# An attention kernel on eight cores: each step's matmuls regrouped by the kind of TensorE tile

## What was changed

`max_pair` is split into `max_base` (64-row tiles) and `max_rel` (32-column tiles), and `exp_unit` into `exp_scores` (two turns of 64-row tiles; a far unit does all of it in the first turn) and `exp_rel` (whole tiles). A step now issues: the first turn of scores, the base of the maxima, the second turn of scores, then the unit's whole-tile relative matmuls and the events of the finished tile, then the relative part of the maxima, the `row`, and the values. Before, a step was: the maxima whole, `row`, the exponent unit whole, values, events. The work of the other engines and their order are as before, and no matmul is added or dropped. The release of a near unit to ScalarE stands at the end of `exp_rel`; the two banks of the maxima are released to VectorE at the end of `max_rel`.

```diff
@@ -321,13 +321,15 @@
                         what, n = before
                         pe.wait_ge(a_free if what == "max" else w_free, n + 1)
 
-                def max_pair(p):
-
-                    order = []
-                    for n, s in enumerate((1, 0)):
-                        bank, before = PLAN["max", 2 * p + n]
-                        order.append((s, bank))
-                        wait_bank(before)
+                def max_order(p):
+
+                    return [(s, PLAN["max", 2 * p + n][0]) for n, s in enumerate((1, 0))]
+
+                def max_base(p):
+
+                    order = max_order(p)
+                    for n in range(2):
+                        wait_bank(PLAN["max", 2 * p + n][1])
                     if p % GC == 0 and p > 0:
                         pe.wait_ge(c_bqp, 2 * (p // GC))
                     c1 = min(L, GQ * p + RBEG)
@@ -338,7 +340,11 @@
                                 w = bd[rows64, p].rearrange("p b h j -> p (b h j)")
                                 nc.tensor.matmul(ps[:, bank, k0:k1], w, kh[rows64, off + k0:off + k1], start=(k0 == 0), stop=True,
                                                  skip_group_check=True, tile_position=(64 * s, 0))
-                    for s, bank in order:
+
+                def max_rel(p):
+
+                    c1 = min(L, GQ * p + RBEG)
+                    for s, bank in max_order(p):
                         for b in range(GQ // J):
                             q0 = GQ * p + J * b
                             k0 = max(0, q0 - LEFT)
@@ -350,20 +356,31 @@
 
                 n_turn = [0]
 
-                def exp_unit(i):
+                def near(i):
+
+                    c, rt = i // LT, i % LT
+                    return [q for q in range(CH * c, CH * c + CH, J) if in_band(rt, q, J)]
+
+                def exp_banks(i):
+
+                    return [ps_b[:, 2 * (i % 2) + n].rearrange("p (h q) -> p h q", q=BQ) for n in range(2)]
+
+                def exp_scores(i, turn):
+
                     c, rt = i // LT, i % LT
                     lt = c * CH // P
                     k0 = RTILE * (rt - 1) if rt > lt else TL + P * rt
-                    y0 = YL + P * rt + YROFF if rt > lt else P * rt + YOFF
-                    if i >= 2:
-                        pe.wait_ge(e_done, i - 1)
-                    if i == 1:
-                        pe.wait_ge(a_free, last_user((B0 + 2, B0 + 3), NPAIR) + 1)
-                    if rt == 0:
-                        pe.wait_ge(d_m[c % 2], 16 * 2 * (c // 2 + 1))
                     q0, bank = CH * c, 2 * (i % 2)
-                    blocks = [q for q in range(q0, q0 + CH, J) if in_band(rt, q, J)]
-                    if not blocks:
+                    if turn == 0:
+                        if i >= 2:
+                            pe.wait_ge(e_done, i - 1)
+                        if i == 1:
+                            pe.wait_ge(a_free, last_user((B0 + 2, B0 + 3), NPAIR) + 1)
+                        if rt == 0:
+                            pe.wait_ge(d_m[c % 2], 16 * 2 * (c // 2 + 1))
+                    if not near(i):
+                        if turn:
+                            return
 
                         for s in range(4):
                             for g in range(2):
@@ -371,27 +388,32 @@
                                 m = nc.tensor.matmul(ps_b[:, bank + g, 2 * CH * s:2 * CH * (s + 1)].rearrange("p (r q) -> p r q", r=2),
                                                      kst[rows64, s, k0:k0 + P], qbd[rows64, s, :, q0:q0 + CH],
                                                      start=(s == 0), stop=True, skip_group_check=True, tile_position=(64 * g, 0))
-                    else:
-
-                        banks = [ps_b[:, bank + n].rearrange("p (h q) -> p h q", q=BQ) for n in range(2)]
+                        m.then_inc(b_full, 1)
+                        return
+                    if turn:
+
+                        pe.wait_ge(h_turn, n_turn[0])
+                    for s in range(4):
+                        for g in range(2):
+                            n = (g + turn) % 2
+                            rows64, h = slice(64 * g, 64 * g + 64), 8 * g + 2 * s
+                            m = nc.tensor.matmul(exp_banks(i)[n][:, h:h + 2], kst[rows64, s, k0:k0 + P], qbd[rows64, s, :, q0 + BQ * n:q0 + BQ * (n + 1)],
+                                                 start=(turn == 0 and s == 0), stop=True, skip_group_check=True, tile_position=(64 * g, 0))
+                    if not turn:
                         n_turn[0] += 1
-                        for turn in range(2):
-                            if turn:
-
-                                pe.wait_ge(h_turn, n_turn[0])
-                            for s in range(4):
-                                for g in range(2):
-                                    n = (g + turn) % 2
-                                    rows64, h = slice(64 * g, 64 * g + 64), 8 * g + 2 * s
-                                    m = nc.tensor.matmul(banks[n][:, h:h + 2], kst[rows64, s, k0:k0 + P], qbd[rows64, s, :, q0 + BQ * n:q0 + BQ * (n + 1)],
-                                                         start=(turn == 0 and s == 0), stop=True, skip_group_check=True, tile_position=(64 * g, 0))
-                            if not turn:
-                                m.then_inc(h_turn, 1)
-                            for q in blocks[turn * len(blocks) // 2:(turn + 1) * len(blocks) // 2]:
-                                n, at = (q - q0) // BQ, q % BQ
-                                m = nc.tensor.matmul(banks[n][:, :, at:at + J], toep[:, y0 - q:y0 - q + P], bq3[:, q // J],
-                                                     start=False, stop=True, skip_group_check=True)
-                    m.then_inc(b_full, 1)
+                        m.then_inc(h_turn, 1)
+
+                def exp_rel(i):
+
+                    c, rt = i // LT, i % LT
+                    lt, q0 = c * CH // P, CH * c
+                    y0 = YL + P * rt + YROFF if rt > lt else P * rt + YOFF
+                    for q in near(i):
+                        n, at = (q - q0) // BQ, q % BQ
+                        m = nc.tensor.matmul(exp_banks(i)[n][:, :, at:at + J], toep[:, y0 - q:y0 - q + P], bq3[:, q // J],
+                                             start=False, stop=True, skip_group_check=True)
+                        if q == near(i)[-1]:
+                            m.then_inc(b_full, 1)
 
                 def values(lt, rt):
                     if rt == 0:
@@ -494,31 +516,40 @@
                         pe.wait_ge(c_kl, 2)
                     if k == 2:
                         pe.wait_ge(c_bqc, 4)
-                    if k < NPAIR:
-                        max_pair(k)
-                        if row_chunk(k) is not None and k < NPAIR - 1:
-                            row(row_chunk(k))
-                    if k == 2:
-                        for n in range(LT):
-                            m = nc.tensor.matmul(ps_b[:, 0, n * P:(n + 1) * P], xT[:, n * P:(n + 1) * P], lw[:, L_WV:L_WV + H],
-                                                 start=(n == 0), stop=True, skip_group_check=True)
-                        m.then_inc(v_full, 1)
                     i = k - AHEAD
                     if i == 0:
                         pe.wait_ge(d_kst, 16 * 6)
                         pe.wait_ge(d_qbd, 16 * NQDMA)
                         pe.wait_ge(c_v, 1)
                         pe.wait_ge(c_po, 1)
+
                     if 0 <= i < NEXP:
-                        exp_unit(i)
-                    i -= LT + 1
-                    if 0 <= i < NEXP and i % (2 * LT) < LT:
-                        values(i // (2 * LT), i % (2 * LT))
+                        exp_scores(i, 0)
+                    if k < NPAIR:
+                        max_base(k)
+                    if 0 <= i < NEXP:
+                        exp_scores(i, 1)
+
+                    if 0 <= i < NEXP and near(i):
+                        exp_rel(i)
+                    for step, what, n in EVENTS:
+                        if step == k:
+                            event(what, n)
+
+                    if k < NPAIR:
+                        max_rel(k)
+                        if row_chunk(k) is not None and k < NPAIR - 1:
+                            row(row_chunk(k))
+                    j = i - (LT + 1)
+                    if 0 <= j < NEXP and j % (2 * LT) < LT:
+                        values(j // (2 * LT), j % (2 * LT))
                     if k == NPAIR - 1:
                         row(NCH - 1)
-                    for step, what, i in EVENTS:
-                        if step == k:
-                            event(what, i)
+                    if k == 2:
+                        for n in range(LT):
+                            m = nc.tensor.matmul(ps_b[:, 0, n * P:(n + 1) * P], xT[:, n * P:(n + 1) * P], lw[:, L_WV:L_WV + H],
```

(2 more changed lines are left out.)

## The program it belongs to

```python
xn = layernorm(x)
q, k, v = (proj(xn, W, b) for W, b in ...)            # (B, 16, L, 8)
attn = einsum('bhld,bhrd->bhlr', q, k) * scale
dist = clip(arange(L)[None, :] - arange(L)[:, None], -64, 8) + 64
rel = einsum('bhld,lrd->bhlr', q, dist_emb[dist]) * scale
attn = softmax(attn + rel)
out = einsum('bhlr,bhrd->bhld', attn, v) @ Wo.T + bo
return x + out + ffn(xn)                               # a small MLP per feature
```

## Baseline

| | before |
|---|---|
| device time, median of three | 102.97 us (102.74 to 103.15) |
| the profiled execution | 102.97 us |
| its span, slowest core | 101.4 us (cores 98.5 to 101.4) |
| TensorE matmul busy | 74.9 us, 74% of the span |
| VectorE busy | 59.0 us, 58% |
| ScalarE busy | 54.3 us, 54% |
| chain that ended last | PE 57%, VectorE 18%, issue 9%, DMA 6%, ScalarE 6% |
| granted TensorE clock in stretch 31.4 to 42.2 us | 0.57 |
| granted clock, 42.2 to 83.0 us | 1.00 |

### Its profile

The page is one execution under the profiler, slowest core; times in us unless marked ns, Lnnn a source line. Parts: engine busy times, 40 slices in busy tenths (PEclk is TensorE's granted clock), DMA queues, the critical chain, the costliest instruction groups (busy, mean ns, idle before and its releaser), DMA issues.

```text
span 101.4 us, 4038 instructions; the slowest of 8 cores (98.5 to 101.4 us)
## 1 busy us (share of the span) xinstructions
PE 74.9 (74%) x1644; PEld 48.9 (48%) x1644; DVE 59.0 (58%) x127; ACT 54.3 (54%) x75; POOL 37.8 (37%) x38
## 2 busy tenths in 40 slices
PE   0000499647956999999968899979889996989640
PEld 0000244425423556667744577657557665767430
DVE  3036728989499599657469945767985551310031
ACT  0054718772287598885476445636653449565300
POOL 6941000007999999998998400000000000000000
PEclk9999999996695555999999999999999999999995
DMA  0970001459630000000000000000000000100000
GB/s 4 228 213 8 0 0 52 150 160 185 114 70 1 0 1 6 0 7 0 6 1 6 3 7 0 6 3 7 0 6 1 6 0 20 39 26 6 0 0 26
DMA packets 3377, 3.48 MB, mean 34 GB/s; under 512 B 672, under 2 KB 3232, under 8 KB 3360
## 3 DMA queue, kind: packets, MB, share of 16 engines
q1 hardware_dynamic: 2448, 1.88, 7.5%
q10 hardware_dynamic: 912, 1.36, 5.4%
HBM read 2.23 MB, written 0.98 MB: 32 GB/s over the span
## 4 chain that ended last, share of the span: by engine, by line
PE 57%; DVE 18%; issue 9%; DMA 6%; ACT 6%; ACTq 1%; DVEq 1%
PE ps L404 13%; PE ps L339 11%; PE ps L392 8%; DVE mcol L613 8%; DMA base<-x 6%; PE ps L346 6%; PE ps L386 6%; PE ps L371 3%; ACT prob L697 3%; PE ps L459 2%; PE ps L503 2%; PE ps L434 2%; DVE bq L601 1%; DVE bd L242 1%; ACT bqc L657 1%
## 5 line engine op out<-in xcount | busy, mean ns | idle before, releaser
L613 DVE TENSOR_REDUCE mcol<-ps 128x1 f16<-128x512 f32 x64 | 41.2, 685 | 16.2 <-PE ps L346 16.0
L697 ACT ACTIVATE prob<-ps 128x1024 f32<-128x1024 f32 x32 | 32.6, 1025 | 24.2 <-PE ps L392 16.4
L339 PE MATMUL ps<-kh,bd 64*128 64x24 f16 (+32 forms) x126 | 14.2, 304 | 7.0 <-DVE mcol L613 3.9
L293 POOL TENSOR_TENSOR bq<-bqc,m4h 128x512 f16<-128x512 f16 x14 | 14.0, 1038 | 14.1 <-ACT bqc L657 14.1
L404 PE MATMUL ps<-prob,vrow 128*16 128x128 f32 x512 | 17.1, 274 | 0.8 <-ACT prob L697 0.8
L404 PEld LDWEIGHTS ps<-prob,vrow 128*16 128x16 f32 x512 | 12.6, 96 | 2.2 <-issue 1.2
L392 PE MATMUL ps<-bq,toep 128*128 128x64 f16 x182 | 11.0, 203 | 0.0
L339 PEld LDWEIGHTS ps<-kh,bd 64*128 64x128 f16 x126 | 4.4, 99 | 12.1 <-issue 11.4
L668 ACT ACTIVATE relu<-s_in,lw 128x256 f32<-128x256 f32 x16 | 8.8, 589 | 1.2 <-issue 1.2
L456 PE MATMUL ps<-ew,xn 128*128 128x128 f32 x4 | 1.2, 446 | 10.9 <-DVE xn L577 10.9
L307 POOL TENSOR_TENSOR relu<-relu 128x1024 f32<-128x1024 f32 (+2 forms) x6 | 8.7, 1453 | 0.9
(11 more groups left out here) (78 smaller groups left out, 70.3 us busy)
## 6 DMA issues: line engine op xcount, KB each, us to landing
kst<-keys_hi ACTq DMA_DIRECT2D x4, 112.0 KB, 3.9
lw<-late SPq DMA_DIRECT2D x1, 440.0 KB, 6.8
base<-x SPq DMA_DIRECT2D x1, 256.0 KB, 6.1
qbd<-q_heads_hi SPq DMA_DIRECT2D x8, 32.0 KB
qbd<-mrow SPq DMA_DIRECT2D x16, 1.0 KB
out<-base SPq DMA_DIRECT2D x4, 64.0 KB, 1.6
traw<-toep_raw SPq DMA_DIRECT2D x1, 224.0 KB, 6.2
keys_hi<-kh ACTq DMA_DIRECT2D x1, 224.0 KB, 3.8
```

The source lines that it names most:

```text
L293: nc.gpsimd.tensor_tensor(bq3[:, b], bqc[:, :, b].rearrange("p h b -> p b h").unsqueeze(3).broadcast_to(shape), m4h[:].unsqueeze(1).unsque ...
L339: nc.tensor.matmul(ps[:, bank, k0:k1], w, kh[rows64, off + k0:off + k1], start=(k0 == 0), stop=True, skip_group_check=True, tile_position= ...
L613: nc.vector.tensor_reduce(mcol[:, k // GC, u % 2, s, u // 2:u // 2 + 1], ps[:, PLAN["max", 2 * k + n][0]], AX_X, ALU.max, negate=True).the ...
L697: nc.scalar.activation(dst, src, ACT.Exp, scale=SCALE).then_inc(e_done, 1)
```

## Expected

Between 31 and 83 us it took TensorE to bound steps with values and VectorE's reductions those between. Steps 13 to 31 +4, steps 7 to 11 -1.5, tail -0.5 gave +2: 104.8 us, range 102.3 to 107.0.

## Timing with the edit

The kernel now needs 11.0% more time.

The changed kernel takes 114.67 us (median of four runs, 113.64 to 115.36) against 103.06 us before in the same session. The ratio is 1.110, with a 95% interval of 1.101 to 1.119. The change makes the kernel 11.6 us slower. In some executions the cores of one die run at a lower clock than the others; every ratio here, and the times given for experiments 2 and 3, where they were two executions of four, leave these out.

The account below looks back on a forecast made before the run.

Parts of the forecast that it names:

- a late release of the maxima: In the new order VectorE's reductions can start only after max_rel, now last; in steps without values nothing covers the wait.
- Steps 13 to 31 take about 44 us instead of 40: Steps 13 to 31, summed step by step: waits of the new order eat the gain, about 44 us instead of 40.
- The event steps were to take about 2.6 us: Six steps whose events wait for VectorE and hold back the next max_rel: about 2.6 us each instead of 1.8.
- the 2.15 us of a near step: Near step without values: 0.83 (reduction and release) + 0.67 + 0.65 (second turn, whole tiles) = 2.15 us, before about 1.8.
- About 1.5 us saved over steps 7 to 11: Steps 7 to 11, where TensorE sets the pace: fewer changes of tile kind save about 1.5 us in all.
- A near step with values saves 0.45 us, a far one 0.22: Steps with values: near goes from seven groups to three, saving 0.45 us; far from four to two, saving 0.22 us.
- the forecast of 4 us over all of them: Value steps, where TensorE sets the pace: fewer changes of tile kind save about 4 us over all of them.
- Perhaps 0.5 us in the tail: Tail of the kernel: fewer changes of tile kind save perhaps 0.5 us.

Follow-up runs that it names:

- experiments 2 and 3: 2: changed kernel, events moved back behind the values, 108.1 us; 3: kernel before, only each near unit's scores and whole tiles grouped, 105.3 us, ratio 1.020.

## Looking back

### Why the prediction was wrong

The forecast was slower, for a late release of the maxima, but by 1.8 us (104.8 us, at most 107.0) where 11.6 were measured. Two steps of it failed: TensorE's clock had no term, which was worth at least 4.7 us, and steps 7 to 11 were to save 1.5 us where the stretch from step 2 to step 13 lost about 2.

**The cause of the outcome: VectorE gets the maxima's banks last in the step.** The relative part of the maxima now stands behind the exponent scores, the whole tiles and the events. VectorE cannot reduce before it, and the next step's base cannot start before VectorE has reduced. With the relative part alone moved back behind the base, the changed kernel took 106.5 us instead of 114.7. With only that part, the turning of the maxima (the row) and the events moved in the kernel before, and no tiles grouped, it took 119.0 us against 103.0. Both directions agree; this is shown. The events that stand ahead of that part carry much of it: with them alone moved to the end of the step, the changed kernel took 108.1 us. It goes two ways. Directly, TensorE and VectorE take turns: in the filled kernel described next, steps 16 to 19 and 24 to 27 take 10.3 and 11.4 us even with TensorE at full clock, against 7.3 and 7.9 before. And through the clock: behind the gaps the granted clock falls from 2.4 to 1.2 GHz. With the gaps filled by 38 zero-weight matmuls, more work in the same order, the changed kernel took 110.0 us, so the clock costs at least 4.7 us of the 11.6.

**"Steps 13 to 31 take about 44 us instead of 40": right at full clock, wrong with the clock that was granted.** From the base of step 13 to the end of step 31 the kernel before took 39.6 us. The changed kernel with its gaps filled, at a granted clock of 1.00 all through, took 43.5 us, and the changed kernel itself 47.4 us. So the sum over these steps was right but for the clock, though in part by luck: the steps without values lost 6.5 us at full clock where the forecast implies about 8, and the steps with values gained 2.7 us where it had 4. The event steps were to take about 2.6 us, and the six took 2.10 to 3.09 us at full clock, 2.59 in the mean. The two steps without values in which a row falls took 3.1 us each, where the 2.15 us of a near step was the only figure given. What made 47.4 us of 43.5 is the next point.

**The clock had no term at all.** The forecast took every matmul at the speed it had before. The longest low stretch of the kernel before, from 31.4 to 40.6 us at a granted clock of 0.50, follows waits of 1.0 and 1.4 us of TensorE, so the profile held the warning. In the changed kernel the clock fell at about 56.6 us, behind waits of 1.40, 0.60 and 0.76 us, and steps 20 to 23 began at half clock: TensorE was never idle in them in either kernel, and they took 9.31 us, where the kernel with filled waits took 8.2 us (60.53 to 68.75) and the kernel before 8.91. The Trainium skill, page "TensorE: Matmul & The Clock Gate", section "HAM oscillation — how this bites in real kernels", describes matmuls that start cold again after every wait for data. This trace agrees in part, with waits for VectorE in the place of transfers: the clock fell behind several of them, and stayed at 1.00 through the first ones, of 1.40 and 0.60 us.

**"About 1.5 us saved over steps 7 to 11": wrong in sign.** From step 2 to step 13 the changed kernel took 21.5 us instead of 19.5 on the slowest core, and 21.8 instead of 19.4 in the median of the cores. Two things stand behind it. The first turn of scores is ahead of the base now, and at steps 7 and 11 it waits for the transfer of the maxima into the query operand, for 1.35 and 0.86 us, with the base and VectorE behind it. The first of these waits only takes the place of one of 1.41 us that the base of step 7 had before; the second is new, and the forecast did not look for it. The other thing is the late release: with the relative part alone moved back, and the transfer waits still there, the stretch took 20.5 us in the median of the cores. The half clock also lasted to 42.7 us instead of 40.6, and step 12 took 3.43 us instead of 2.42; how much of the loss the clock is was not isolated.

**"A near step with values saves 0.45 us, a far one 0.22": the far one is exact, the near one was 0.33.** A far step went from 1.84 to 1.61 us, 0.11 us for each change of tile kind. A near one went from 2.63 to 2.30 us. The two turns of scores of a near unit depend on each other, and the whole tiles between them had been hiding that: with the grouping inside the unit alone, the kernel before took 105.3 us instead of 103.1, and a near unit 1.23 us instead of 1.12. In the change the base stands between the turns and covers that wait. Of the changed kernel's value steps only 13 to 15 show the gain net, 5.56 instead of 6.31 us, and the forecast of 4 us over all of them did not come: steps 20 to 23 start at half clock, and with the gaps filled they too gained, 8.2 instead of 8.9 us. Behind a row the next base must also await two reductions and a copy.

**"Perhaps 0.5 us in the tail": not gained either.** From step 28 to the end it was 28.3 instead of 27.7 us in the median of the cores. The slowest core lost more, 31.1 instead of 27.9 us, at a mean clock of 0.83 instead of 0.95; it alone fell to half clock once more, at about 94 us, and why it did was not found out.

### What to carry to other kernels

When a producer engine feeds a slower consumer through a short ring of buffers, the instructions that complete a buffer belong as early in the step as they can be; whatever is put between base and completion must be charged to the consumer, not to the producer. Before grouping work by kind, list the waits that each group carries with it, and ask which dependent pair the old interleaving was hiding: a change of tile kind saved was worth 0.11 us here, a wait moved to the wrong place 0.6 to 1.4 us. And a plan that lets TensorE idle at more places needs a term for its clock, read from how the profile of the old kernel looks after its own gaps.

### What the runs showed of the hardware that was not expected

Adding 38 matmuls that multiply by zero, placed in waits, made the changed kernel 4.7 us faster, and the mean granted clock of its cores rose from between 0.81 and 0.87 to between 0.94 and 0.98. No single wait in the part from step 16 on was longer than about 1.5 us; several in a row were enough for the clock to fall.

The saving from two neighbouring groups of the same tile kind was the same 0.11 us whether the second group was 4 matmuls over 512 columns (0.22 instead of 0.32 us) or 32 of 128 columns (0.88 instead of 1.00). Two groups of the same kind with a semaphore between them lose it again: 0.15 us of wait, and 0.44 us from start to start for a group that takes 0.22.
